# U kept in a PSUM bank of its own, and layer 2 split anew between ScalarE and VectorE

### Which function is being tuned?

```python
def _L0_rec_ref(x, Ws, bs):                     # x: 2048 x 16 x 256
    xk, outs = x, []
    for i in range(3):
        z = einsum('bfe,bge->bfge', x, xk).reshape(B_, F_ * F_, E_)
        z = swapaxes(z, 1, 2)
        z = einsum('bcl,oc->bol', z, Ws[i]) + bs[i][None, :, None]
        z = sum(relu(z), axis=-1)
        outs.append(z)
        xk = broadcast_to(z[:, :, None], (B_, F_, E_))
    return concatenate(outs, axis=1)
z = _L0_rec_ref(e, Ws, bs)                      # 2048 x 48
h = concatenate([z, dense_ctx], axis=1)
h = maximum(h @ W_top1 + b_top1, 0.0)
h = maximum(h @ W_top2 + b_top2, 0.0)
y = h @ W_top3
```

### Which lines change?

The second half of U's way is dropped: `u_sb` and its copies (`keep_turned_u`) are gone, U is turned into `ps_u`, a bank of its own, and both engines read it there. z of layer 0 goes through `keep_z0` to `zt`, and the products read z from `zt`; `ps_z` is one bank instead of two. `BY_SCALAR` goes from 6 to 8. The third layer product stands after product 9 instead of 8. `turn_u` moves from the early part of TensorE's list to the end of the tile's, ahead of the transposes of the next tile's block 1, and waits for all layer products of the tile before. `scale_u` stands right after the sums of layer 1, ahead of the copy of block 2 and the clip of group B.

```diff
-LAYER_AFTER = (2, 3, 8, 10)
-BY_SCALAR = 6
+LAYER_AFTER = (2, 3, 9, 10)
+BY_SCALAR = 8
...
-        ps_x, ps_pairs, ps_misc, ps_z = ps[0:4], ps[4], ps[5], ps[6:8]
+        ps_x, ps_pairs, ps_misc, ps_u, ps_z = ps[0:4], ps[4], ps[5], ps[6], ps[7]
...
+        def u_of(layer):
+            return ps_u[:, :].rearrange("p (f l o) -> p l o f", f=F, l=L - 1)[:, layer, :, :]
...  layer_product (VectorE)
                 if layer == 0:
-                    dve.wait_ge(u_ready, s + 1)
-                    dve.wait_ge(added, NG * (s + 1))
+                    dve.wait_ge(u_turned, s + 1)
+                    dve.wait_ge(z0_kept, s + 1)
                 else:
-                    dve.wait_ge(z1_ready, s + 1)
+                    dve.wait_ge(zsummed, NZ * s + 2)
+                    dve.wait_ge(zscaled, s + 1)
...
-                z = ps_z[s % 2][:, O * layer:O * layer + gs]
+                z = zt[:, s, O * layer:O * layer + gs]
-                u = u_sb[:, s % 2, layer, outputs, :]
+                u = u_of(layer)[:, outputs, :]
...  ScalarE
-            def keep_turned_u(s):
-                act.wait_ge(u_turned, s + 1)
...
-            def keep_z(s):
+            def keep_z0(s):
+                act.wait_ge(added, NG * (s + 1))
+                nc.scalar.activation(zt[:, s, 0:O], ps_z[:, 0:O], ACT.Copy).then_inc(z0_kept, 1)
+
+            def scale_u(s):
                 act.wait_ge(zsummed, NZ * s + 2)
-                nc.scalar.activation(ps_z[s % 2][:, O:2 * O], zt[:, s, O:2 * O], ACT.Copy)
-                nc.scalar.activation(zt[:, s, 0:O], ps_z[s % 2][:, 0:O], ACT.Copy).then_inc(z1_ready, 1)
...
-                    last = nc.scalar.activation(zprods[:, 1, :, g, :], u_sb[:, s % 2, 1, :, :], ACT.Copy,
+                    last = nc.scalar.activation(zprods[:, 1, :, g, :], u_of(1), ACT.Copy,
                                                 scale=zt[:, s, O + g:O + g + 1])
...
                 evacuate(t, 3, 0)
+                if steps:
+                    keep_z0(t - 1)
...
-                keep_turned_u(t)
...
                     layer_sum(t - 1, 1, 5)
-                    keep_z(t - 1)
+                    scale_u(t - 1)
                 if more:
                     evacuate(t + 1, 2, 0)
                 top_slot(t, 2)
                 clip(t, "B")
                 if more:
                     evacuate(t + 1, 2, 1)
-                if steps:
-                    scale_u(t - 1)
...  TensorE
             def turn_u(s):
                 pe.wait_ge(u_kept, s + 1)
+                if s:
+                    pe.wait_ge(zprods_ready, NZ * s)
                 for i in range(FB):
-                    last = nc.tensor.transpose(ps_misc[:, P * i:P * (i + 1)], u_all[:, P * i:P * (i + 1)], ident[:])
+                    last = nc.tensor.transpose(ps_u[:, P * i:P * (i + 1)], u_all[:, P * i:P * (i + 1)], ident[:])
...
                 contract(t, 2)
-                turn_u(t)
                 contract(t, 3)
...
                 add_sums(t, "inner")
                 top_slot(t, 4)
+                turn_u(t)
                 if more:
                     transposes(t + 1, 1, 0)
                 contract(t, 10)
```

### What did one profiled run look like?

How to read it: one execution, slowest core, us unless ns; L and a number is a source line. 1 busy time by engine, 2 the same in 40 slices (tenths; PEclk the granted TensorE clock), 3 DMA queues, 4 the chain that set the end, 5 groups by cost and what they waited for, 6 DMA issues and landing times.

```text
span 590.9 us, 11123 instructions
## 1 busy us (share of the span) xinstructions
PE 507.7 (86%) x4120; PEld 232.3 (39%) x4120; DVE 554.8 (94%) x300; ACT 496.5 (84%) x1482; POOL 450.6 (76%) x305
## 2 busy tenths in 40 slices
PE   1699788888878898989989898998989899898975
PEld 1344343333334443344434344443444344343434
DVE  1799999999999999989999999999999999999974
ACT  1353989898998999797999989899998989999884
POOL 6776978889797988879797888979798887917100
PEclk9999999999999999999999999999999999999997
DMA  3633032130303122130303113030312213010000
GB/s 93 162 90 90 11 108 64 52 92 21 105 19 99 45 72 74 41 102 11 108 28 90 54 56 89 27 108 10 99 46 67 77 37 108 2 36 2 1 1 0
DMA packets 16081, 35.43 MB, mean 60 GB/s; under 512 B 7254, under 2 KB 7643, under 8 KB 16028
## 3 DMA queue, kind: packets, MB, share of 16 engines
q0 software_dynamic: 12288, 33.57, 19.7%
q1 hardware_dynamic: 3740, 1.15, 0.9%
HBM read 34.70 MB, written 0.01 MB: 59 GB/s over the span
## 4 chain that ended last, share of the span: by engine, by line
PE 32%; POOL 25%; DVE 23%; issue 11%; ACT 7%; DMA 1%; DVEq 0%; POOLq 0%; ACTq 0%
DVE prods L285 14%; POOL gathered L230 13%; PE ps L591 12%; POOL inner L218 12%; DVE zprods L304 8%; PE ps L566 6%; PE ps L690 5%; PE ps L634 4%; ACT zprods L430 3%; PE ps L621 3%; PE ps L677 2%; ACT xt L378 1%; ACT zprods L445 1%; DVE zprods L336 1%; ACT zprods L532 1%
## 5 line engine op out<-in xcount | busy, mean ns | idle before, releaser
L285 DVE TENSOR_TENSOR prods<-ps,xt 128x2048 f32<-128x2048 f32 x192 | 428.0, 2279 | 9.6 <-ACT xt L378 7.5
L230 POOL DMA_INDIRECT gathered<-in_tbl,idx x256 | 245.6, 959 | 78.3 <-issue 73.2
L430 ACT ACTIVATE zprods<-zprods,bias_sb 128x256 f32<-128x256 f32 x480 | 238.5, 510 | 0.0
L591 PE MATMUL ps<-prods,w_sb 128*32 128x512 f32 x1536 | 207.6, 607 | 23.1 <-DVE prods L285 23.0
L218 POOL TENSOR_TENSOR inner<-xt 128x3072 f32<-128x3072 f32 (+2 forms) x45 | 204.8, 4586 | 19.9 <-ACT xt L378 19.5
L566 PE MATMUL ps<-ident,gathered 128*128 128x128 f32 x512 | 84.9, 292 | 39.8 <-DVE prods L285 21.8
L304 DVE TENSOR_TENSOR zprods<-ps,u_sb 128x2048 f32<-128x2048 f32 (+1 forms) x60 | 112.7, 1878 | 2.0 <-ACT zt L439 2.0
L378 ACT ACTIVATE xt<-ps 128x512 f32<-128x512 f32 x128 | 75.7, 591 | 36.2 <-PE ps L566 36.2
L566 PEld LDWEIGHTS ps<-ident,gathered 128*128 128x128 f32 x512 | 57.8, 148 | 113.0 <-issue 101.8
L430 ACT ACTIVATION_READ_ACCUMULATOR zprods<-zprods,bias_sb 128x1 f32 x480 | 97.2, 203 | 0.0
L634 PEld LDWEIGHTS ps<-pick_sb,relus 128*128 128x128 f32 x544 | 66.8, 191 | 52.9 <-ACT relus L401 30.7
(11 more groups left out here) (33 smaller groups left out, 170.6 us busy)
## 6 DMA issues: line engine op xcount, KB each, us to landing
gathered<-in_tbl,idx POOLq DMA_INDIRECT x256
wt<-in_w_top SPq DMA_DIRECT2D x1, 512.0 KB, 4.3
idx<-in_ids SPq DMA_DIRECT2D x1, 128.0 KB, 2.1
zt<-in_dense SPq DMA_DIRECT2D x1, 128.0 KB, 3.3
wt<-in_w_top SPq DMA_DIRECT2D x1, 128.0 KB, 3.9
ident<-in_identity SPq DMA_DIRECT2D x1, 64.0 KB, 1.9
w_sb<-in_w SPq DMA_DIRECT2D x1, 64.0 KB, 1.9
out_y<-y SPq DMA_DIRECT2D x3, 1.5 KB
```

The lines of the kernel that those rows point to most:

```text
L230: pool.indirect_dma_start(out=gathered[:, t % 2, f, :], out_offset=None, in_=tables[f], in_offset=bass.IndirectOffsetOnAxis(ap=idx[:, F * ...
L285: nc.vector.tensor_tensor(piece(prods[:, (NP * t + n) % RING, :]), over_f(x_bank(g, c)[:, :]), over_g(columns(t, f, c)), ALU.mult).then_in ...
L430: last = nc.scalar.activation(z, z, ACT.Relu, bias=bias12_sb[:, o:o + 1], accum_out=zt[:, s, O + o:O + o + 1])
L591: last = nc.tensor.matmul(ps_pairs[ROWS * q:ROWS * (q + 1), :], w0_sb[:, part, c, :], prods[:, (NP * t + n) % RING, BANK * q:BANK * (q + 1 ...
```

### What were the times without the change?

| | |
|---|---|
| median of 3 runs | 592.64 us (591.34 to 592.83) |
| profiled execution | 592.71 us, span 590.9 us |
| VectorE (DVE) busy | 554.8 us, 94% |
| TensorE (PE) busy | 507.7 us, 86% |
| ScalarE (ACT) busy | 496.5 us, 84% |
| GpSimd (POOL) busy | 450.6 us, 76% |
| granted TensorE clock | 0.994 of full |

### What was expected?

VectorE was taken to bound the kernel inside a tile, with ScalarE close behind. Saving 8.0 us less 3.3 for stalls and 0.5 at the end gives 4.2 us, so 592.6 becomes 588.4 us, range 583.8 to 595.5.

### Did it help?

New time over old: 1.029, so slower.

| | before | after |
|---|---|---|
| median | 592.49 us (590.80 to 592.85, 6 runs) | 610.75 us (605.63 to 611.46, 6 runs) |
| profiled execution | 592.71 us, span 590.9 us | 605.72 us, span 603.9 us |
| VectorE busy | 554.8 us | 547.1 us |
| ScalarE busy | 496.5 us | 493.7 us |

The kernel became slower: the ratio is 1.029 (95% interval 1.0264 to 1.0316), 18.3 us by the medians. The execution that was profiled is one of the shortest of the six; its span is 13.0 us longer than before.

The account below looks back on a forecast made before the run.

Parts of the forecast that it names:

- Fewer columns for VectorE in layer 2: VectorE's two layer 2 products, the 1280-column one cut to 1024: 0.27 us less each, 8.0 us over 15 tiles.
- reading U from PSUM costs nothing: VectorE's products: no cost expected, since one operand came from PSUM before and z now lies in SBUF instead.
- All on the path: VectorE bounds each tile, so the whole 8.0 us of saved product work was counted as shortening the kernel.
- ScalarE's load stays level: ScalarE gains two scalings, about 0.42 us each, and loses four copies of turned U, 0.77 us together, and one small copy.
- The clip of group B, behind eight scalings: In ScalarE's list: the clip comes after eight scalings, which can hold up a contraction by some tenths of a us.
- top-layer work in the way in four tiles only: Four tiles with a top-layer job in the slot near the tile's end stall 0.5 to 0.9 us, others 0 to 0.2.
- The loss inside the tiles: Stalls from the turning of U at tile ends and from the late clip: about 3 us, entered as 3.3.
- The turning of U ahead of the transposes: On TensorE at the tile's end: 0.66 us of turning delays the transposes; with the clip's delay, about 3 us in all.
- The end costs 0.3 to 0.8 us more: At the kernel's end one small copy joins the chain, 0.3 to 0.8 us, entered as 0.5.
- TensorE has only 1.3 us a tile to spare: Rival: TensorE late at every tile's end, VectorE waits 0.9 us in each of 15, 13.5 us, 598 us; slower given 0.19.

### Why was the prediction wrong?

**The main cause is where the scalings of U stand in ScalarE's list.** The change moved them from behind to ahead of the copy of block 2, a copy for the top network and the clip of group B. In tiles with top-layer work TensorE's inner contraction needs the bank which that top copy frees. It idles for it, 2.2 to 2.3 us in four tiles and 0.5 to 1.5 us in four more, and is late until the tile's end, where VectorE waits for its next transposes. The kernel before with only this move, and its own six scalings, took 606.2 us against 592.2 on the same chip. That is 14.0 us, against 18.3 us for the whole change; 3.4 of the 14.0 come from half clock after two of the gaps. In the other direction, the changed kernel with the scalings late again and independent of VectorE took 596.9 us.

**Why they can't just go back.** With eight scalings moved back and nothing else, the kernel took 613.0 us. U now lies in one PSUM bank that both engines read, and VectorE's third layer product is made to wait until the scalings end: 28.5 us of such waits, up to 4.4 us each, took the place of the waits at the tiles' first products, which fell from 27.0 to 6.3 us. The scalings stand either in TensorE's way or in VectorE's. A copy of half of U in SBUF, 0.38 us a tile, took away both the TensorE gaps for the top copy and VectorE's waits for the scalings.

**Why the saving was not to be had in full either.** GpSimd takes 33.6 us for the gathers and inner products of a tile, and in the early tiles it waits for no other engine; before, VectorE's 33.57 us a tile hid this. With VectorE 0.54 us quicker, three of these tiles still last 33.57 to 33.72 us, and with the scalings put back and fed from a copy in SBUF 33.46 to 33.56 us.

Point by point:

- *Fewer columns for VectorE in layer 2 save 0.27 us a product, 8.0 us in all, all of it on the path, and reading U from PSUM costs nothing.* Right in the sizes: 1479 ns became 1209 ns, the 2048-column product stayed at 2276 ns against 2278, and VectorE's busy time fell by 7.7 us. "All on the path" was wrong: GpSimd, which the reckoning left out, holds the early tiles at 33.6 us, and in eight tiles VectorE had already waited at the tile's end before, 0.2 to 1.5 us each.
- *ScalarE's load stays level.* Right: 496.5 and 493.7 us busy. But the load was not the question. The order was.
- *The clip of group B, behind eight scalings, holds up a contraction by some tenths.* **This is the step that failed.** The clip did that, by 0.5 to 0.7 us in three tiles. But the top-layer copy in the same place was left out. The work held up by it was the inner contraction, by 2.2 to 2.3 us in the four tiles where that copy is of the top network's first layer, and by 0.5 to 1.5 us in four others. I had put top-layer work in the way in four tiles only; VectorE's waits over 1 us stand at the ends of ten. The loss inside the tiles was put at 3.3 us in all; the waits at the tiles' first products grew by 18.0 us.
- *The turning of U ahead of the transposes costs about 3 us.* Right in size: moved behind the transposes it gave 3.3 us (607.3 against 610.6) and, with the scalings moved as well, 3.1 us.
- *The end costs 0.3 to 0.8 us more.* Too small: VectorE's wait ahead of the last tile's products of layer 1 went from 3.3 to 5.9 us. With only the scalings moved back it was 3.3 us again, and in the kernel before with only the scalings moved up 4.7 us, so most of this belongs to the main cause. With the scalings late and fed from SBUF it was still 4.5 us.
- *TensorE has only 1.3 us a tile to spare, so VectorE waits 0.9 us more at every tile's end, 598 us.* The way in which it could end slower was the right one: TensorE late at the tile's end. Its size was not: the lateness came from a gap in the middle of the tile, and VectorE's wait was up to 3.6 us in a tile. The 1.3 us was misread too. It sets TensorE's 32.27 busy us of a window of 36.50 us against a tile of 33.57; in that tile TensorE is busy 30.50 us.
- *Nothing was said of TensorE's clock.* In one execution of the changed kernel the granted clock fell to 0.50 after two of four gaps of 2.2 to 2.3 us, each time stretching the inner contraction from 2.8 to over 4.1 us and the tile by 1.6 to 1.7 us. Another execution had the same four gaps and no such fall. They took 610.7 and 605.7 us, of which these two tiles explain 3.3 us.

What stays open: with both waits away the kernel is still 4.7 us slower than before, though VectorE has less to do. One part is shown by its trace: in one kind of tile (34.92 us against 34.12) ScalarE works without a gap from the scalings to the copy that VectorE waits for, eight scalings take 3.29 us where six took 2.50, and the copy comes 0.87 us later. The turning of U at the tile's end, worth 3.1 to 3.3 us in two other pairs of kernels, can be another part. How the rest divides is not shown, as that kernel was run neither with six scalings nor with U turned early.

### What carries over to other kernels?

When work is moved within an in-order engine, list what stands between its old and its new place, and ask of each item which engine waits for it and with what slack; the load of the engine says nothing of that. Before a saving on the busiest engine is counted, look for another engine that goes through the same period without waiting: here GpSimd, with 76% busy, needed 33.6 us a tile, as much as VectorE. When a copy is dropped so that two engines read one PSUM bank, count the ordering between them as a cost: it ties the place of one engine's work to the other's. An engine that has little slack in a period carries a gap of its own into the next point at which the bounding engine needs it.

### What did the runs show of the hardware?

A VectorE product whose U came from PSUM with a stride of 32 elements, and z from SBUF, took 2276 ns, as with U packed in SBUF and z in PSUM (2278 ns). A scaling of 256 elements on ScalarE was slightly cheaper from PSUM, 490 ns against 506 ns from SBUF. An idle stretch of 2.2 us in the middle of a kernel at full clock was followed by half clock in some executions and not in others, and where it was, VectorE's wait at that tile's end was 4.5 us instead of 2.9.
